# Second layer norm's variance from the first, half of the normalisation on ScalarE, key parts on GpSimd

## The edit

- `parts_of_pek` goes from DVE to GpSimd, behind GpSimd's constants (it waits there for `ext` as it did on DVE).
- Of each group of four tiles DVE normalises two and ScalarE two, as `rstd * x + shift` with `shift = -mean * rstd`, a new small DVE operation per quarter with a new semaphore `s_shift`. ScalarE's tiles of a quarter stand ahead of its two copies of that quarter. PE waits for both halves (`s_xn` and the new `s_xna`), and so does DVE ahead of the residual factors. This holds for both expert layers; the attention's layer norm stays on DVE.
- The second layer norm takes no statistics. The mean of a normalised row is taken as zero, and its variance as `rstd * rstd * variance`, three small operations ahead of the logits; eps is added as before. The Sqrt of all tiles goes ahead of Exp on ScalarE, and `inverse_deviations` goes between the subtraction of the maximum and the wait for Exp on DVE. `neg_mean` and the bias of line 694 are gone.

```diff
@@ GpSimd, behind the constants
+            parts_of_pek()
...
@@ ScalarE, expert_layer
+                def second_half_of_xn(c):
+                    act.wait_ge(s_shift, 4 * n + c + 1)
+                    for t in range(8 * c, 8 * c + 8):
+                        if t % 4 >= 2:
+                            i = nc.scalar.activation(xn[:, t, :], x_sb[:, t, :], ACT.Identity,
+                                                     bias=shift[:, t:t + 1], scale=rstd[:, t:t + 1])
+                            if t % 4 == 3:
+                                i.then_inc(s_xna, 1)
...
-                for k in range(NXB):
-                    act.wait_ge(s_tr, tr + k + 1)
-                    nc.scalar.copy(xnT[:, 512 * k:512 * k + 512], tr_bank(tr + k)).then_inc(s_trf, 1)
-                    if k in (1, 3):
-                        root(QUARTERS[(k + 3) // 2])
+                for c in range(4):
+                    second_half_of_xn(c)
+                    for k in (2 * c, 2 * c + 1):
+                        act.wait_ge(s_tr, tr + k + 1)
+                        nc.scalar.copy(xnT[:, 512 * k:512 * k + 512], tr_bank(tr + k)).then_inc(s_trf, 1)
+                    if c < 2:
+                        root(QUARTERS[c + 2])
+                root(ALL)
                 act.wait_ge(s_centred, n + 1)
                 nc.scalar.activation(logit, logit, ACT.Exp).then_inc(s_exp, 1)
-                root(ALL)
                 act.wait_ge(s_zin, n + 1)
                 for t in range(NT):
-                    last = nc.scalar.activation(zt[:, t, 0:D], xn[:, t, :], ACT.Identity,
-                                                bias=neg_mean[:, t:t + 1], scale=rstd[:, t:t + 1])
+                    last = nc.scalar.activation(zt[:, t, 0:D], xn[:, t, :], ACT.Identity, scale=rstd[:, t:t + 1])
@@ TensorE, expert_layer
                     pe.wait_ge(s_xn, n * NXB + k + 1)
+                    pe.wait_ge(s_xna, n * NXB + k + 1)
@@ VectorE
+            def normalise(src, dst, done, tiles=range(NT), shared=False):
                 inverse_deviations(tiles)
+                if shared:
+                    a = slice(tiles[0], tiles[-1] + 1)
+                    v.scalar_tensor_tensor(out=shift[:, a], in0=mv[:, a, 0], scalar=-1.0, in1=rstd[:, a],
+                                           op0=ALU.mult, op1=ALU.mult).then_inc(s_shift, 1)
                 for t in tiles:
+                    if shared and t % 4 >= 2:
+                        continue
...
-                    parts_of_pek()
                 dve.wait_ge(s_xn, (n + 1) * NXB)
+                dve.wait_ge(s_xna, (n + 1) * NXB)
                 v.tensor_scalar(res_scale, rstd, 0.5, 1.0, ALU.mult, ALU.add)
...
-                row_statistics(xn, range(NT // 2))
+                step(v.tensor_tensor(vare, rstd, rstd, ALU.mult))
+                step(v.tensor_tensor(vare, vare, mv[:, :, 1], ALU.mult))
+                v.tensor_scalar(vare, vare, EPS, None, ALU.add).then_inc(s_sqrt_in, 1)
...
-                step(row_statistics(xn, range(NT // 2, NT)))
+                inverse_deviations(done=s_zin)
                 dve.wait_ge(s_exp, n + 1)
...
-                variances()
...
-                inverse_deviations()
-                v.scalar_tensor_tensor(out=neg_mean, in0=mv[:, :, 0], scalar=-1.0, in1=rstd, op0=ALU.mult,
-                                       op1=ALU.mult).then_inc(s_zin, 1)
```

More of the change, by code:

```diff
@@ L101, in macaron_block @@
         mv = place(NT * 2)[0].rearrange("p (t s) -> p t s", s=2)
-        vare, s0, r0, rstd = (place(NT)[0] for _ in range(4))
+        vare, s0, r0, rstd, shift = (place(NT)[0] for _ in range(5))
         x_sb, _ = place(NT * D)
@@ L143, in macaron_block @@
         scan = place(2 * P)[0]
-        neg_mean = place(NT)[0]
         idx_words = place(E * NJ)[0]
@@ L214, in macaron_block @@
         s_trf = sem("transposed_bank_read")
-        s_xn = sem("xn_ready")
+        s_xn, s_xna = sem("xn_ready"), sem("xn_ready_by_scalar")
+        s_shift = sem("shifts_ready")
         s_z = sem("table_rows_ready")
@@ L542, in _, with parts_of_pek @@
                                base=2 * P - 2, pattern=[[-1, PW]], channel_multiplier=1).then_inc(s_const, 1)
+            def parts_of_pek():
+                pool.wait_ge(s_trf, 1)
+                step(pool.tensor_copy(ext_part[:, 0], ext))
+                step(pool.tensor_tensor(ext_rest, ext, ext_part[:, 0], ALU.subtract))
+                step(pool.tensor_copy(ext_part[:, 1], ext_rest))
+                pool.tensor_tensor(ext_part[:, 2], ext_rest, ext_part[:, 1], ALU.subtract).then_inc(s_ext, 1)
+                n = PW - 1
+                step(pool.tensor_tensor(step_rest[:, 0:n], ext[:, 0:n], ext[:, 1:PW], ALU.subtract))
+                step(pool.tensor_copy(step_part[:, 0, 0:n], step_rest[:, 0:n]))
+                step(pool.tensor_tensor(step_rest[:, 0:n], step_rest[:, 0:n], step_part[:, 0, 0:n], ALU.subtract))
+                step(pool.tensor_copy(step_part[:, 1, 0:n], step_rest[:, 0:n]))
+                pool.tensor_tensor(step_part[:, 2, 0:n], step_rest[:, 0:n], step_part[:, 1, 0:n], ALU.subtract).then_inc(s_ext, 1)
+            parts_of_pek()
             def expert_layer(n):
@@ L1141, in _, with inverse_deviations @@
             roots = [0]
-            def inverse_deviations(tiles=range(NT)):
+            def inverse_deviations(tiles=range(NT), done=None):
                 a = slice(tiles[0], tiles[-1] + 1)
@@ L1151, in inverse_deviations @@
                 step(v.tensor_scalar(r0[:, a], r0[:, a], 0.5, None, ALU.mult))
-                step(v.reciprocal(rstd[:, a], r0[:, a]))
-            def normalise(src, dst, done, tiles=range(NT)):
+                last = v.reciprocal(rstd[:, a], r0[:, a])
+                if done:
+                    last.then_inc(done, 1)
+                else:
+                    step(last)
+            def normalise(src, dst, done, tiles=range(NT), shared=False):
                 inverse_deviations(tiles)
+                if shared:
+                    a = slice(tiles[0], tiles[-1] + 1)
+                    v.scalar_tensor_tensor(out=shift[:, a], in0=mv[:, a, 0], scalar=-1.0, in1=rstd[:, a],
+                                           op0=ALU.mult, op1=ALU.mult).then_inc(s_shift, 1)
                 for t in tiles:
+                    if shared and t % 4 >= 2:
+                        continue
                     i = v.tensor_scalar(dst[:, t, 0:D], src[:, t, :], mv[:, t, 0:1], rstd[:, t:t + 1],
                                         ALU.subtract, ALU.mult)
-                    if t % 4 == 3:
+                    if t % 4 == (1 if shared else 3):
                         i.then_inc(done, 1)
[L1162 to L1174, removed]
             def slot_constants():
@@ L1200, in expert_layer @@
                         if c:
-                            normalise(x_sb, xn, s_xn, range(8 * c - 8, 8 * c))
-                    parts_of_pek()
+                            normalise(x_sb, xn, s_xn, range(8 * c - 8, 8 * c), shared=True)
                 dve.wait_ge(s_xn, (n + 1) * NXB)
+                dve.wait_ge(s_xna, (n + 1) * NXB)
                 v.tensor_scalar(res_scale, rstd, 0.5, 1.0, ALU.mult, ALU.add)
-                v.scalar_tensor_tensor(out=res_bias, in0=mv[:, :, 0], scalar=-0.5, in1=rstd, op0=ALU.mult,
-                                       op1=ALU.mult).then_inc(s_res, 1)
-                row_statistics(xn, range(NT // 2))
+                v.tensor_scalar(res_bias, shift, 0.5, None, ALU.mult).then_inc(s_res, 1)
+                step(v.tensor_tensor(vare, rstd, rstd, ALU.mult))
+                step(v.tensor_tensor(vare, vare, mv[:, :, 1], ALU.mult))
+                v.tensor_scalar(vare, vare, EPS, None, ALU.add).then_inc(s_sqrt_in, 1)
                 dve.wait_ge(s_logit, n + 1)
@@ L1464, in next_layer @@
                 def next_layer(c):
-                    normalise(x_sb, xn, s_xn, range(8 * c, 8 * c + 8))
+                    normalise(x_sb, xn, s_xn, range(8 * c, 8 * c + 8), shared=True)
                 normalised(0)
```

## What the kernel has to compute

```python
xf = x.reshape(-1, d)                                  # x here is layernorm(x)
scores = jax.nn.softmax(xf @ gate_w.T, axis=-1)        # 8 experts
vals, idx = jax.lax.top_k(scores.T, k)                 # k = 512 tokens for each expert
y = xf[flat_idx].reshape(k, n, d)
y = (y - mu) * jax.lax.rsqrt(var + LN_EPS) * ln_w + ln_b   # a second layer norm, of rows already normalised
h = gelu(jnp.einsum('knd,nfd->knf', y, fc1s) + b1s)
out = (jnp.einsum('knf,ndf->knd', h, fc2s) + b2s) * kept_w[..., None]
xf = xf.at[flat_idx].add(out.reshape(k * n, d))
```

## The kernel as it stood

| | |
|---|---|
| runs | 923.72, 916.47, 922.71 us; median 922.71 |
| profiled execution | 923.29 us; its span 921.6 us, granted TensorE clock 0.854 on average |
| busy share of the span | PE 72%, DVE 55%, ACT 32%, POOL 24% |
| 0 to 47 us | layer 0 up to the search |
| 47 to 92 us | search, counts and slots |
| 92 to 214 us | gathers, experts, scatters of layer 0 |
| 214 to 697 us | attention |
| 697 to 747 us | layer 1 up to the search |
| 747 to 921.6 us | the rest of layer 1 |

### Its profile

The page is one execution under the profiler, slowest core; times in us unless marked ns, Lnnn a source line. Parts: engine busy times, 40 slices in busy tenths (PEclk is TensorE's granted clock), DMA queues, the critical chain, the costliest instruction groups (busy, mean ns, idle before and its releaser), DMA issues.

```text
span 921.6 us, 29236 instructions
## 1 busy us (share of the span) xinstructions
PE 659.0 (72%) x12366; PEld 534.3 (58%) x12366; DVE 509.5 (55%) x1713; ACT 294.6 (32%) x473; POOL 221.4 (24%) x219
## 2 busy tenths in 40 slices
PE   3511999821767999997999799999962811699850
PEld 3500567510336888886888688988862800266640
DVE  7977322144724566765666475867657787613210
ACT  2290143350633223332232223232322264043410
POOL 2000648863532000000000000032100000348864
PEclk9999999975975599998999899999886555579985
DMA  5182123325496223331424142443360506013332
GB/s 127 33 250 91 43 27 42 42 25 148 156 253 168 47 60 72 71 65 41 82 48 86 21 92 42 92 84 65 78 145 17 183 2 186 22 31 45 42 31 20
DMA packets 99531, 73.27 MB, mean 80 GB/s; under 512 B 26937, under 2 KB 92626, under 8 KB 99282
## 3 DMA queue, kind: packets, MB, share of 16 engines
q1 hardware_dynamic: 86226, 57.01, 25.8%
q0 software_dynamic: 13184, 14.43, 10.1%
HBM read 44.34 MB, written 27.01 MB: 77 GB/s over the span
## 4 chain that ended last, share of the span: by engine, by line
PE 50%; DVE 16%; POOL 14%; issue 10%; DMA 6%; ACT 1%; SPq 1%; DVEq 0%; POOLq 0%; ACTq 0%
PE banks L1014 11%; PE banks L1017 10%; PE banks L1080 5%; PE banks L1039 5%; PE banks L1070 5%; POOL out_dram L566 5%; POOL x_mid L566 5%; DVE arena L1131 3%; POOL arena L555 3%; PE banks L1031 2%; PE banks L856 2%; DVE arena L1157 1%; DMA x_mid<-arena 1%; PE banks L943 1%; DVE arena L1378 1%
## 5 line engine op out<-in xcount | busy, mean ns | idle before, releaser
L787 ACT ACTIVATE arena<-banks 128x1024 f32<-128x1024 f32 x96 | 98.3, 1024 | 226.5 <-PE banks L1039 226.5
L1378 DVE TRANSPOSE_TENSOR_REDUCE arena<-banks 128x32 f32<-128x1024 f32 x96 | 120.0, 1250 | 58.2 <-PE banks L1017 57.4
L1014 PE MATMUL banks<-arena 128*128 128x32 bf16 x3072 | 127.2, 194 | 17.0 <-issue 11.6
L1014 PEld LDWEIGHTS banks<-arena 128*128 128x128 bf16 x3072 | 106.7, 101 | 37.5 <-issue 34.7
L1017 PE MATMUL banks<-arena 64*128 64x32 bf16 x3072 | 109.6, 175 | 1.5 <-issue 1.4
L1017 PEld LDWEIGHTS banks<-arena 64*128 64x128 bf16 x3072 | 90.1, 94 | 11.4 <-issue 1.8
L555 POOL DMA_INDIRECT arena<-table,arena x64 | 61.8, 965 | 126.2 <-DVE arena L1288 107.9
L613 POOL COPY arena<-arena 128x576 f32 (+1 forms) x8 | 5.3, 667 | 320.6 <-PE banks L1070 320.6
L718 ACT ACTIVATE arena<-banks,arena 128x512 f32<-128x512 f32 x64 | 44.0, 687 | 95.5 <-PE banks L943 95.5
L943 PE MATMUL banks<-arena 128*128 128x512 f32 x128 | 65.7, 651 | 1.8 <-DVE arena L1320 1.8
L1039 PE MATMUL banks<-arena 128*128 128x64 bf16 x1536 | 65.7, 199 | 1.4 <-issue 1.3
(11 more groups left out here) (181 smaller groups left out, 1012.5 us busy)
## 6 DMA issues: line engine op xcount, KB each, us to landing
query_parts<-arena SPq DMA_DIRECT2D x8, 768.0 KB, 4.8
arena<-query_parts SPq DMA_DIRECT2D x16, 384.0 KB
table<-arena SPq DMA_DIRECT2D x2, 2176.0 KB, 9.4
arena<-in_L_ffn_fc2s_dram SPq DMA_DIRECT2D x4, 1024.0 KB, 10.7
arena<-query_parts SPq DMA_DIRECT2D x16, 256.0 KB
key_parts<-arena SPq DMA_DIRECT2D x8, 384.0 KB, 5.8
arena<-key_parts SPq DMA_DIRECT2D x8, 384.0 KB
head_outputs<-arena SPq DMA_DIRECT2D x128, 18.0 KB
```

What stands on the lines that cost most here:

```text
L787: nc.scalar.activation(dst, psum[:, 2 * r:2 * r + 2, :].rearrange("p u (h n) -> p u h n", h=H), ACT.Exp, scale=HD ** -0.5).then_inc(s_prob, 1)
L1014: pe.matmul(sc[:, :, 2 * a:2 * a + 2], rel_k[:, y:y + P], q_st[:, r, :, q0 + 2 * a:q0 + 2 * a + 2], start=(a == 0), stop=False, skip_group ...
L1378: step(v.tensor_reduce(mp, psum[:, 2 * (s % 3):2 * (s % 3) + 2, :].rearrange("p u (h n) -> p (u h) n", n=32), AX.X, ALU.max, apply_transpo ...
```

## Forecast, written ahead of the run

DVE was taken to set the pace after the gate's logits, PE before them. A gain of 10.2 us less 0.4 lost gave 9.8: the profiled 923.29 becomes 913.5, the median 922.71 becomes 912.9; range 907 to 918.5 us.

## Timing with the edit

The edit saved 0.78% of the run time.

Ten runs of each kernel on one chip: the changed kernel has a median of 912.52 us (909.24 to 914.79), the kernel before 918.92 us (916.47 to 923.72). The ratio is 0.9922 with a 95% interval of 0.9899 to 0.9945: 7.2 us less, 5.1 to 9.3. So it is faster, by less than 1%. (The two medians alone differ by 6.4 us, inside the same interval.) The predicted 912.9 us lies beside the median, but its gain of 9.8 us was taken from a median of 922.71 in three runs, which with ten runs is 918.92. What has to be explained is 7.2 us where 9.8 were forecast.

The account below looks back on a forecast made before the run.

Parts of the forecast that it names:

- the prediction's own chances: Whole kernel: faster by over 1% 0.53, same 0.44, slower 0.03; the forecast's 0.64 split into 0.40 faster, 0.24 within.
- Part 1: DVE behind the logits, both expert layers: without second-norm statistics 4.43 us in place of 9.55, 5.12 less per layer.
- The identity ahead of the logits at no cost: DVE's short variance operations and ScalarE's Sqrt ahead of the logits: hidden by PE's last gates (3.23 us), cost nothing.
- Part 2, layer 0: Normalisation shared with ScalarE, layer 0: logits at 36.25 to 36.7 against 36.52, gain 0, bounds -0.3 and +0.3 us.
- ring gaps: Quarter ends, where PE and ScalarE wait for each other: 0 to 0.2 us uncovered at two boundaries per layer.
- the forecast's own sign: Layer 0's gate: logits within 0.3 us of 36.5 would show the forecast right.
- Part 2, layer 1: Third group's start in layer 1: 0.2 us earlier, bounds 0 and 0.9, taken back by the ring gaps.
- Part 3: Key parts on GpSimd beside DVE's second quarter in layer 0: 0 to 1.0 us lost, 0.4 taken.
- slack 2.1 us: Layer 0's third group: DVE's part stands at 17.7, PE wants it at 19.8.
- Rival A: Layer 0: GpSimd shuts DVE out for all 6.2 us, price 4.1, gain 6.1, median 916.6; chance 0.22.
- Rival C: PE pays the wait for ScalarE's tiles at all 16 groups: 13.9 us lost, slower by 4.1, median 926.8; chance 0.05.
- Rival B: Layer 1's groups: TensorE keeps its high clock, about 1.5 us per group, 5.8 more gained, median 907.2; chance 0.09.

Follow-up runs that it names:

- part 1 alone: The kernel before with only the second layer norm changed (no statistics, variance by the identity): ratio 0.9891, 10.0 us less.
- the new order: The changed kernel with key parts back on DVE, layer 0's first quarter normalised by DVE alone, the second quarter normalised earlier: ratio 0.9831 to the kernel before.
- all together: The new order with inverse_deviations ahead of the logits and 56 memsets at DVE's start: median 900.7 us, ratio 0.9804 to the kernel before.

## Looking back

### Why the prediction was right, and where it was not

The time was right, the gain too large. By the prediction's own chances the result fell among the 0.24 for a gain within 1%, not the 0.40 for over 1%. By its steps:

- **Part 1** (5.12 us per layer, bounds 4.8 to 5.4): right, 5.28 measured in both layers and in part 1 alone. Line 1241 starts 2.11 us behind the maximum where 2.20 was forecast, and the rest took 2.16 where 2.23 was.
- **The identity ahead of the logits at no cost**: right; the Sqrt was done at 34.50, the logits came at 37.00.
- **Part 2, layer 0** (36.25 to 36.7): right, 36.35 and 36.36 without GpSimd beside it. The ring gaps (0 to 0.2 at two boundaries) measured 0.24 (24.53 - 21.84 - 2.45) at the end of the second quarter and 0.14 (29.57 - 26.98 - 2.45) at the end of the third, for which none was forecast. In the changed kernel the logits came at 37.00, outside the forecast's own sign of 36.5 within 0.3; that is part 3's doing and the later first group's.
- **Part 2, layer 1**: the step "I take 0.2, ... and the ring gaps take it back" failed in its first half. Counted from PE's output projection of the third quarter (690.61 and 690.45), the third group stood 23.44 us on with the split and 23.43 in part 1 alone, so there was no gain for the gaps to take back: 0.4 us lost.
- **Part 3** ("0 to 1.0 us lost in layer 0; I take 0.4"): mechanism right, size off. The lock cost 0.4 us in the profiled execution and 1.0 on average over four profiles (0.4 to 1.6). The step that failed is "slack 2.1 us" set against half of GpSimd's 6.2 us: GpSimd was at it for 7.0 us (14.49 to 21.48), and a held DVE operation pushes the next one into GpSimd's next. The slack was taken at the third group, which came without a wait; DVE's delay reached PE a quarter later, as the 0.50 us ahead of the fifth. Rival A's sign was there (8-column operations of 0.77 at 16.79 and 0.50 at 17.83, and four tiles of 2.31), but not its 4.1 us: bn_stats are not held.
- **The search loops**: no term of the sum. With "Removed per layer: 32 bn_stats, 32 bn_aggr" and the two other parts, all that follows moved up in DVE's program, the loops by 84 and 159 instructions, and both came to stand badly: 1.6 us.

Sum: part 1 gained 0.3 more and part 2 0.2 in layer 0; part 3 took 0.6 more, the later first group beside it 0.2, layer 1's gaps 0.4, the loops 1.6. 9.8 + 0.3 + 0.2 - 0.6 - 0.2 - 0.4 - 1.6 = 7.5 us, against 7.2 measured, in an interval of 5.1 to 9.3 that would hold other sums too. The 912.9 us came true by luck: the median of before had been 3.8 us too high in its three runs, and that hid a gain that was too large.

Rival C did not come: PE waits at the ends of quarters alone. Rival B (whose median is 907.1 by its own terms, not 907.2) did not come in the changed kernel, whose groups ran at a granted clock of 0.50 and at 2.45 us, but its mechanism is real, as the new order shows.

### What to carry to other kernels

Test each part of a change alone: here one part alone did no worse than all three, by the traces better; the split gained nothing until the order of the engines' work was changed, and the part on GpSimd only cost. An engine that has slack on average can still stand in the way by the order of its program, and an operation that moves to GpSimd costs what DVE's operations beside it lose. Where a tight loop follows, look at its back edge too after any edit ahead of it.

### What the runs showed of the hardware

- A DVE loop of 50 records a pass, five jumps back, took 38.1 us or 38.5 to 39.0 us depending on where it stands in DVE's program; each jump back cost about 0.1 us more (waits of 2.6 against 2.1 us for five), and in some kernels one more pause of 0.2 to 0.3 us stood in the first pass. The remainder by 128 orders all 28 loops; why it does was not tried.
- GpSimd's operations held fp32 tensor_scalar of 128 columns on DVE (3.58 us for eight in place of 2.14) and two-input operations of 8 columns (0.84 in place of 0.17), but not bn_stats (1.63 beside it, 1.64 without).
- Where PE's idle gap was closed, the granted clock stayed at 1.00 for two more groups of 1.28 us. In layer 0 the windows' granted clock doesn't tell the two speeds apart: it reads 1.00 from 18 to 22 in the kernel with all together, where transposes took 1.09 us, and 1.00 from 17 to 20 in the new order, where they took 0.63. The trace of the first has no record of the clock ahead of 107.8 us, so its 1.00 is no measurement; that of the second has 1.00 from 16.8 to 20.2 and 0.50 behind it, in step with its groups.
